# Layer 3: gate and up as a 2x2 block product with seven products, two batches at a time

### Which function is being tuned?

```python
HIDDEN = 512; INTER = 2048; SCALE = 64.0
x = fwht(x * SU_ug) / SCALE                          # fwht: Walsh-Hadamard transform
x_up = x @ W_up.T * (Wscale_ug[:INTER] * SCALE)
x_gate = x @ W_gate.T * (Wscale_ug[INTER:] * SCALE)
x = jax.nn.silu(x_gate) * x_up
x = fwht(x * SU_dp) / SCALE
x = x @ W_down.T * (Wscale_dp * SCALE)
```

### What was edited?

Gate and up of one t are the two rows of a 2x2 block matrix (A11, A12 over A21, A22), whose columns are the two halves of the 512 inputs. Two batches side by side are the other matrix: column 1 (B11, B21) is the first batch, column 2 (B12, B22) the second. The four blocks of the result are made from seven products of sums of blocks instead of eight products of blocks. Each product is 2 x 3 matmuls of 128x512. The weight sums (`mix`) are made on VectorE from the loaded weights, the input sums T1 to T4 once for each pair of batches. The partial products are joined in PSUM, on ScalarE (`seed`) and on VectorE (`second_sum` to `sooner_up`).

The order of the work is new as well: the first two batches run through all 8 chunks, then the other two, which makes 16 steps (n) of two groups (t = 0, 1). The first step alone keeps the plain products. The 8 downs of the step before stand between a step's two groups, except in steps 7 and 15, where they follow both. Inputs of batches 2 and 3 are made in steps 2 to 7. Weights are loaded and split in both passes. Gate and up have PSUM banks 0 to 3, the downs banks 4 to 6, and bank 7 is for the inputs. Cut to its core:

```diff
-WCOLS = 2 * GU + DN
+BLOCK = 2 * P
+S2, A11, S1, S4, S3, A12, A22 = range(7)
+A21 = S1
+B11, B21, B22, T3, T2, T1, T4 = range(7)
+B12 = 7
+SUMS_AS_MADE = (T1, T2, T3, T4)
+FIRST_RENEWED, RENEWED = (T2, T1, T4, T3), (T2, B11, T1, B22, T3, B21, T4)
+RAW = 7 * BLOCK
...
+    def sum_of(self, eng, q, kind):
+
+        a, b, op = {T1: (B12, B11, ALU.subtract), T2: (B22, T1, ALU.subtract), T3: (B22, B12, ALU.subtract), T4: (B21, T2, ALU.subtract)}[kind]
+        if kind == T1:
+            eng.wait_ge(*self.E("zraw").at(CT * (2 * q + 2) - 1))
+        else:
+            eng.wait_ge(*self.E("sum_of_z").at(4 * q + SUMS_AS_MADE.index(kind) - 1))
+        eng.tensor_tensor(self.whole[kind], self.whole[a], self.whole[b], op).then_inc(*self.E("sum_of_z").inc)
...
+            def seed(n, t):
+                g = of(n, t)
+                eng.wait_ge(*part_done("p6", g))
+                if g:
+                    eng.wait_ge(*E("h0").at(2 * ((g - 1) // 2 + 1) + (g - 1) % 2))
+                eng.activation(u2, banks[first_bank(g)], ACT.Copy).then_inc(*E("seed").inc)
+
+            def product(bank, t, w, z, first=True):
+
+                n = 0
+                for k in range(2):
+                    rows = slice(w * BLOCK + k * P, w * BLOCK + (k + 1) * P)
+                    cols = slice(k * TIME, (k + 1) * TIME)
+                    for part, of_z in ((wh, zh), (wh, zl), (wl, zh)):
+                        done = eng.matmul(bank, part[t][:, rows], of_z[:, z, cols], start=first and n == 0, stop=n == 5, skip_group_check=not first)
+                        n += 1
+                return done
...
+            def group(n, t):
+
+                g = of(n, t)
+                near, far = banks[first_bank(g)], banks[2 - first_bank(g)]
+                def renewed(kind):
+                    if t == 0 and (n == NCHUNK or n == 1 and kind in SUMS_AS_MADE):
+                        eng.wait_ge(*inp.E("low").at(inp.nth(n // NCHUNK, kind)))
+
+                eng.wait_ge(*w_lo[t].at(2 * n))
+                if g == 0:
+                    eng.wait_ge(*inp.E("zraw").at(2 * CT - 1))
+                    eng.wait_ge(*inp.E("z_low").at(2 * CT - 1))
+                else:
+                    eng.wait_ge(*sum_done("u4", g - 1))
+                renewed(T2)
+                product(near, t, S2, T2).then_inc(*E("part").inc)
+                if g:
+                    eng.wait_ge(*silu_done((g - 1) // 2 + 1, 0, (g - 1) % 2))
+                renewed(B11)
+                product(banks[1], t, A11, B11).then_inc(*E("part").inc)
+                if g:
+                    eng.wait_ge(*sum_done("c12", g - 1))
+                renewed(T1)
+                product(far, t, S1, T1).then_inc(*E("part").inc)
+                eng.wait_ge(*E("seed").at(g))
+                renewed(B22)
+                product(near, t, S4, B22).then_inc(*E("part").inc)
+                eng.wait_ge(*w_lo[t].at(2 * n + 1))
+                if g:
+                    eng.wait_ge(*sum_done("c21", g - 1))
+                renewed(T3)
+                product(banks[3], t, S3, T3).then_inc(*E("part").inc)
+                renewed(B21)
+                eng.wait_ge(*sum_done("u2", g))
+                product(banks[1], t, A12, B21, first=False).then_inc(*E("part").inc)
+                eng.wait_ge(*sum_done("c22", g))
+                renewed(T4)
+                product(banks[3], t, A22, T4, first=False).then_inc(*E("part").inc)
+
+            def down(n, b, o):
+                j = 8 * n + CT * b + o
+                high, low = down_parts(n)
...
+                k = 0
                 for t in range(HT):
+                    rows = slice(t * CH + o * P, t * CH + (o + 1) * P)
+                    for w, h in ((high, hh), (high, hl), (low, hh)):
+                        last = eng.matmul(banks[4 + j % DOWN_BANKS], w[:, rows], h[b][t], start=k == 0, stop=k == 3 * HT - 1)
+                        k += 1
+                last.then_inc(*E("down").inc)
...
+                    down(0, b, o)
+                group(1, b)
+            for n in range(2, N):
+                group(n, 0)
+                if n in SWAPPED:
+                    group(n, 1)
+                for b in range(2):
+                    for o in range(CT):
+                        down(n - 1, b, o)
+                        if n == 3 and b == 1:
+                            if o == 0:
+                                eng.wait_ge(*E("h1").at(1))
+                            inp.cols_of_tile(eng, 2, o)
+                        if n == 5 and b == 0:
+                            inp.turn(eng, 2, o)
+                        if n == 5 and b == 1:
+                            inp.cols_of_tile(eng, 3, o)
+                        if n == 6 and b == 1:
+                            inp.turn(eng, 3, o)
+                if n not in SWAPPED:
+                    group(n, 1)
+            for b in range(2):
+                for o in range(CT):
+                    down(N - 1, b, o)
...
+            def mix(n, t):
+
+                slot = lambda k: start.raw[t][:, k * BLOCK:(k + 1) * BLOCK]
+                eng.wait_ge(*start.raw_in[t].at(2 * n + 1))
+                eng.tensor_tensor(slot(S3), slot(A11), slot(A21), ALU.subtract)
+                link(eng, eng.tensor_tensor(slot(S1), slot(A21), slot(A22), ALU.add), link.n)
+                link(eng, eng.tensor_tensor(slot(S2), slot(S1), slot(A11), ALU.subtract), link.n)
+                eng.tensor_tensor(slot(S4), slot(A12), slot(S2), ALU.subtract).then_inc(*E("mix").inc)
...
+            def second_sum(n, t):
+                g = of(n, t)
+                eng.wait_ge(*part_done("p1", g))
+                eng.wait_ge(*E("seed").at(g))
+                eng.tensor_tensor(u2, banks[1], u2, ALU.add).then_inc(*E("sum").inc)
+
+            def fourth_sum(n, t):
+                g = of(n, t)
+                eng.wait_ge(*sum_done("u2", g))
+                eng.wait_ge(*part_done("p5", g))
+                eng.tensor_tensor(u4, banks[2 - first_bank(g)], u2, ALU.add).then_inc(*E("sum").inc)
+
+            def later_gate(n, t):
+                g = of(n, t)
+                eng.wait_ge(*sum_done("u4", g))
+                eng.wait_ge(*part_done("p3", g))
+                eng.wait_ge(*E("hl1").at(2 * (n - 1) + t))
+                eng.tensor_tensor(hf[1][t], banks[first_bank(g)], u4, ALU.add).then_inc(*E("sum").inc)
+
+            def later_up(n, t):
+                g = of(n, t)
+                eng.wait_ge(*part_done("p7", g))
+                eng.tensor_tensor(u4, banks[3], u4, ALU.add).then_inc(*E("sum").inc)
+
+            def sooner_up(n, t):
+                g = of(n, t)
+                eng.wait_ge(*part_done("p4", g))
+                eng.tensor_tensor(u2, banks[3], u2, ALU.add).then_inc(*E("sum").inc)
...
+            for n in range(1, N):
                 for t in range(HT):
+                    second_sum(n, t)
+                    fourth_sum(n, t)
+                    if n + 1 < N:
+                        mix(n + 1, t)
+                    last = n == SWAPPED[0] and t == 1
+                    if last:
+                        inp.low_of(eng, 1, T2)
+                    later_gate(n, t)
+                    if last:
+                        inp.low_of(eng, 1, B11)
+                    later_up(n, t)
+                    if last:
+                        inp.low_of(eng, 1, T1)
+                    hidden(n, 1, t)
+                    sooner_up(n, t)
+                    hidden(n, 0, t)
+                    if n == 3 and t == 0:
+                        inp.weigh_second(eng, 2)
...
+                    if n == 6 and t == 1:
+                        inp.sum_of(eng, 1, T1)
+                        inp.sum_of(eng, 1, T2)
+                    if n == 7 and t == 0:
+                        inp.sum_of(eng, 1, T3)
+                        inp.sum_of(eng, 1, T4)
+                    if (t == 1) == (n in SWAPPED):
+                        for b in range(1 if n == 1 else 0, 2):
+                            for o in range(CT):
+                                add(n - 1, b, o)
...
+            for b in range(2):
+                for o in range(CT):
+                    add(N - 1, b, o)
```

More of the change, by code:

```diff
@@ L1590, in load_ratio @@
[L1590 to L1597, removed]
+        if i == 1:
+            eng.wait_ge(*self.gathered[TPB - 1].at(1))
+        elif i >= 2:
+            eng.wait_ge(*self.E("cols_of_y").at(CT * i + CT - 1))
@@ L1859, in _ @@
                     eng.wait_ge(*E("gate_up").at(NB - 1))
-                    start.load_weights(eng, 0)
+                    for t in range(HT):
+                        start.load_gate_up(eng, 0, t)
+                    start.load_down(eng, 0)
                 for n in block_of(j, 1, 1):
@@ new lines, in gated_ffn @@
+    N = 2 * NCHUNK
+    SWAPPED = (NCHUNK - 1, N - 1)
+    DOWN_BANKS = 3
+    PARTS, SUMS = ("p6", "p1", "p5", "p3", "p7", "p2", "p4"), ("u2", "u4", "c12", "c22", "c21")
+    of = lambda n, t: 2 * (n - 1) + t
```

(297 more changed lines are left out.)

478 lines of the change are left out of this document (253 added, 225 removed).

### What did one profiled run look like?

One profiled execution on the slowest core, in us unless ns is written; L12 is line 12 of the kernel. 1 busy time (PEld: TensorE's weight loads), 2 busy tenths in 40 slices (PEclk: granted clock), 3 DMA queues, 4 the chain that ended last, 5 costly groups with the idle time before them and its releaser, 6 DMA issues.

```text
span 1667.0 us, 19087 instructions
## 1 busy us (share of the span) xinstructions
PE 1456.6 (87%) x6123; PEld 926.7 (56%) x6156; DVE 1142.4 (69%) x1722; ACT 968.8 (58%) x1269; POOL 467.9 (28%) x434
## 2 busy tenths in 40 slices
PE   5676579998986799997689999678999999999999
PEld 2222234444442466664544444356788888888887
DVE  6899679999997899995877777976522222222223
ACT  5756499999995799996347787744321121221211
POOL 0000133544430222220044554453231331321211
PEclk9999799999997999998789999989999999999999
DMA  7866642222204998874845454562210110100002
GB/s 283 281 202 209 238 157 67 73 64 70 76 20 122 278 222 209 209 183 145 326 125 179 143 193 138 172 209 81 75 38 1 38 39 1 39 3 36 0 13 89
DMA packets 105493, 210.34 MB, mean 126 GB/s; under 512 B 11508, under 2 KB 28404, under 8 KB 101684
## 3 DMA queue, kind: packets, MB, share of 16 engines
q1 hardware_dynamic: 90500, 173.72, 30.5%
q0 software_dynamic: 14896, 35.40, 9.7%
HBM read 140.13 MB, written 52.17 MB: 115 GB/s over the span
## 4 chain that ended last, share of the span: by engine, by line
PE 46%; DVE 3%; DMA 2%; issue 1%; POOL 1%; ACT 1%; SPq 0%; DVEq 0%; POOLq 0%; ACTq 0%
PE ffn_po L2553 11%; PE ffn_pg L2533 10%; PE ffn_pu L2533 10%; PE moe_psum L1940 8%; PE moe_psum L1961 4%; PE moe_psum L1928 1%; PE moe_psum L1879 1%; PE moe_psum L1951 0%; DMA rows_of_z<-moe_zrow 0%; PE ffn_pg L1680 0%; PE ffn_pu L1680 0%; DVE up_front L1615 0%; DMA in_part<-expert_out,moe_source 0%; DVE up_front L1652 0%; PE ffn_po L1622 0%
## 5 line engine op out<-in xcount | busy, mean ns | idle before, releaser
L2618 DVE SCALAR_TENSOR_TENSOR up_front<-ffn_pu,ffn_up_scale,up_front 128x512 f32<-128x512 f32 x64 | 47.9, 750 | 279.2 <-PE ffn_pu L2533 271.8
L2462 ACT ACTIVATE up_front<-ffn_pg,ffn_gate_chunk 128x512 f32<-128x512 f32 x64 | 43.7, 688 | 313.3 <-PE ffn_pg L2533 313.3
L2506 POOL TENSOR_TENSOR ffn_hl<-up_front,ffn_hh 128x512 fp32r<-128x512 f32 x64 | 83.1, 1301 | 373.9 <-ACT ffn_hh L2469 373.9
L2628 DVE SCALAR_TENSOR_TENSOR x<-ffn_po,ffn_out_scale,x 128x512 f32<-128x512 f32 x128 | 95.5, 750 | 74.5 <-PE ffn_po L2553 74.5
L2553 PE MATMUL ffn_po<-ffn_hh,ffn_wh 128*128 128x512 f32 x256 | 101.7, 397 | 6.3 <-POOL ffn_hl L2506 6.3
L2533 PE MATMUL ffn_pg<-zhi,ffn_wh 128*128 128x512 f32 x256 | 102.6, 401 | 0.0
L2553 PE MATMUL ffn_po<-ffn_hh,ffn_wl 128*128 128x512 f32 x256 | 101.1, 395 | 0.0
L2533 PE MATMUL ffn_pu<-zhi,ffn_wh 128*128 128x512 f32 x256 | 101.0, 395 | 0.0
L2553 PE MATMUL ffn_po<-ffn_hl,ffn_wh 128*128 128x512 f32 x256 | 100.6, 393 | 0.0
L2533 PE MATMUL ffn_pg<-zhi,ffn_wl 128*128 128x512 f32 x256 | 100.4, 392 | 0.0
L2533 PE MATMUL ffn_pu<-zhi,ffn_wl 128*128 128x512 f32 x256 | 100.4, 392 | 0.0
(11 more groups left out here) (355 smaller groups left out, 3952.7 us busy)
## 6 DMA issues: line engine op xcount, KB each, us to landing
wkv_k<-in_fside SPq DMA_DIRECT2D x64, 256.0 KB, 4.4
ratio<-wkv_fn SPq DMA_DIRECT2D x64, 256.0 KB, 3.0
wkv_ek<-exp_k SPq DMA_DIRECT2D x48, 256.0 KB, 3.2
wkv_ekv<-exp_k_times_v SPq DMA_DIRECT2D x48, 256.0 KB, 4.1
expert_out<-moe_eo SPq DMA_DIRECT2D x39, 256.0 KB
up_front<-in_gated SPq DMA_DIRECT2D x8, 1024.0 KB, 5.0
x<-in_x SPq DMA_DIRECT2D x4, 1024.0 KB, 7.1
down_first_a<-in_down_raw SPq DMA_DIRECT2D x16, 256.0 KB, 2.8
```

Source lines behind the costliest of these rows:

```text
L2462: eng.activation(hf[t], p_g[t][:, :], ACT.Silu, scale=scale).then_inc(*E(f"silu{t}").inc)
L2506: eng.tensor_tensor(hl[t][slot % 2][:, :], hf[t], hh[t][slot % 2][:, :].bitcast(F32), ALU.subtract).then_inc(*E(f"hl{t}").inc)
L2618: eng.scalar_tensor_tensor(hf[t], p_u[t][:, :], scale, hf[t], ALU.mult, ALU.mult).then_inc(*E(f"h{t}").inc)
L2628: eng.scalar_tensor_tensor(x[:, o, :], p_o[:, o, :], out_s[:, o:o + 1], x[:, o, :], ALU.mult, ALU.add).then_inc(*E("x").inc)
```

### What were the times without the change?

| what | value |
|---|---|
| time, median of 3 (range) | 1668.29 us (1666.85 to 1668.76) |
| span of the profiled execution | 1667.0 us |
| TensorE busy over the span | 1456.6 us (87%) |
| VectorE / ScalarE / GpSimd busy | 1142.4 / 968.8 / 467.9 us |
| TensorE busy from 1240 to 1640 us | 400.00 of 400.00 us |
| VectorE / ScalarE / GpSimd busy there | 110.79 / 74.63 / 98.10 us |

### What happened to the run time?

Slower: a run takes 5.4% more time than it did.

| kernel | median of the executions | ratio to before (95% interval) | span of the profiled execution |
|---|---|---|---|
| before | 1668.53 us | 1 | 1667.0 us |
| after | 1760.01 us (1751.14 to 1766.53) | 1.0541 (1.0501 to 1.0581) | 1749.3 us |

What follows compares the result with a forecast made beforehand. The prediction took TensorE to bound the layer where the change acts. From 1668 us it took 41 for matmuls and 6 at the start, and added 10 for waits: 1631 us, range 1619 to 1650.

Steps and rivals of the forecast that it cites:

- The matmuls: Gate and up on TensorE: 6 of 48 matmuls fewer in each of 30 groups, 180 matmuls or 41.2 us less.
- VectorE's time for the sums: VectorE's sums, weight sums and products need about 19 us of a 30.2 us step, so ordinary groups run almost without a gap.
- a chain of sums that is too long: Rival in the follow-ups: VectorE's sums outlast a 9.6 us group with four PSUM banks, whatever GpSimd does; no chance given.
- The strongest way to a slower time: Sums in sequence through few PSUM banks: 1.8 us wait in all 30 groups, 54 us, giving 1675 us; chance of slower 0.06.
- Waits with input work and the start: Groups with input work or step 7's split renewal wait about 1 us each, 10 us together; the start gains 6 us.

### Why was the prediction wrong?

The prediction was 1631 us (1619 to 1650), by four steps: 41 us less matmul work, 19 us of VectorE work in each step of 30 us so that groups run almost without a gap, 10 us of waits in the groups with input work, 6 us gained at the start. Measured were 1760.0 us, against 1668.5 before.

**The matmuls.** This step held, but for a small widening of their distance told below. With GpSimd's subtractions of the weights taken out, a step of two groups and 8 downs took 30.7 us, where 132 matmuls were forecast at 30.2 and two steps of before took 33.0 us.

**VectorE's time for the sums.** This is the step that failed, and what it left out is the main cause of the slowdown. It took each 256-wide weight sum at 0.35 us, half of 0.684 us for a 512-wide one that nothing held (682 to 686 ns in all 8 cases; a 256-wide one takes 0.42 us by itself), and concluded that ordinary groups run almost without a gap. As VectorE's own work the 19 us were right: 18.6 us in a step of 30.7 us, once GpSimd no longer subtracted the weights. The conclusion was not. In the change the first two of the four sums took 1.81 and 1.20 us on average, since GpSimd was subtracting the high part from the weights at the time. GpSimd's subtraction, which reads two SBUF tiles, takes 2.0 us at the median for 768 columns and 2.5 us for 1024, and a VectorE instruction with two SBUF operands that begins meanwhile stands until it ends: all 42 weight sums that began within a GpSimd subtraction ended 0.28 to 0.29 us after it. VectorE sums with one operand in PSUM took 0.69 us at most, 30 times out of 30, of which 29 lay beside a GpSimd subtraction. The weight sums stand right ahead of the sum for the up block of the second batch, which the seventh product needs, so TensorE waited in 27 of 30 groups, 59.8 us in all; with 24.3 us for late adds to x and some smaller ones its waits grew from 10.0 to 89.7 us, where 10 us more had been forecast, and about 25 us more were lost at its lower clock level after waits. That this is the cause, and not a chain of sums that is too long, was shown by taking the subtractions of the weights from GpSimd (ScalarE wrote a copy of the weights in their place) while VectorE's program stayed as it was: the four sums took 0.42 us each, the waits for the up block fell to 13.5 us, those for the adds to 4.0 us, and the time to 1662.8 us, 97 us less than the change. With all work kept and the subtractions cut into pieces of 256 columns it fell to 1708.3 us; with the weight sums on GpSimd, to 1692.6 us. In that last version a step of the second pass took 30.7 us as well. Neither of the two that keep all work came below the time before.

The Trainium skill states this in "SBUF — State Buffer", section "Who interferes with whom": "A DVE instruction with two SBUF inputs contends with a GpSimd instruction that reads SBUF", while a VectorE instruction with at most one SBUF input, outside the 2-port perf modes, does not. By the section "SBUF: two separate sides" of the same page of the Trainium skill, whichever of the two starts first gets the shared pair of ports for its whole instruction and the other fully blocks. The trace agrees: beside GpSimd a sum of two SBUF tiles took 2.20 us for 0.42, and a sum with PSUM never more than 0.69 us. It agrees on the other order too: GpSimd's 512-wide subtraction, 1.30 us at the median, took up to 2.26 us where a VectorE instruction with two SBUF operands was under way before it.

The sign of it was there to be read in the trace before: VectorE's weighing of the gathered rows, 128x512 products with two SBUF operands, took 2.74 us for four of them from 1126.68 us on, with no GpSimd arithmetic beside them, and 4.62 us for four from 1160.38 us on, beside two GpSimd subtractions (1160.15 to 1163.12 us):

```profile
1126.68 2.74 DVE L1615 SCALAR_TENSOR_TENSOR up_front<-in_part,moe_weight,up_front 128x512 f32<-128x512 f32 x4
1160.38 4.62 DVE L1615 SCALAR_TENSOR_TENSOR up_front<-ffn_wl,moe_weight,up_front 128x512 f32<-128x512 f32 x4
1160.15 2.97 POOL L2506 TENSOR_TENSOR ffn_hl<-up_front,ffn_hh 128x512 fp32r<-128x512 f32 x2 [15.73 <-ACT ffn_hh L2469]
```

The prediction compared how full each engine was (19 us of VectorE and less of GpSimd in 30 us, which would both have fitted), and not which instructions run at the same time.

**The strongest way to a slower time.** The prediction named a wait of 1.8 us at the end of every group, 54 us together and 1675 us in all, because the chain of sums would be too long for the PSUM banks. The place and the size of this wait were near (59.8 us in 27 groups), but that is luck: the cause is refuted, since the same chain fits once GpSimd does not hold it. Most of the 85 us from there to 1760 us were not in it: the late adds to x (24.3 us), the lower clock level (25 us more than before) and the wider distance of matmuls, and the gain at the start that did not come.

**Waits with input work and the start.** Both were too hopeful even without the collision. In the version in which GpSimd does not subtract the weights, TensorE still waited about 20 us after 1160 us (where 10 were forecast), 6.0 us of them in step 8 for weights whose load is issued right behind that of the down weights, and lost some 7 us more than before at the lower clock level (14.3 for 7.6). At the start, from 1100 to 1160 us, TensorE was busy 51.1 us of 60 in it, just as before the change, so the 6 us were not gained. A third piece was not foreseen: the distance of matmuls at the higher level was 0.2324 us for 0.2290, 7 us over some 2000 matmuls. Together these are about 30 of the 32 us between 1631 and 1663 us; the account is rough, as the profiled execution of that version took 1668 us. Why matmuls lie 1.5% further apart stays open.

### What carries over to other kernels?

An engine's free time is not enough to place new work: for VectorE and GpSimd one also has to ask which of their instructions will run at the same time, and which of them read two SBUF operands. Where a change puts such VectorE instructions ahead of something that TensorE waits for, look at what GpSimd does in that stretch, and keep one operand in PSUM, give the GpSimd work to ScalarE where it can do it (here shown only with plain copies in place of the subtractions), or cut it into short pieces. Moving the VectorE instructions to GpSimd freed the way to the up block here and held the next ones with two SBUF operands.

### What was not expected of the hardware?

A 128x256 sum of 0.42 us took up to 2.61 us beside GpSimd: it began 0.15 us after a GpSimd subtraction of 2.48 us and ended 0.28 us after it, so nearly the whole GpSimd instruction was added to it. A wait of TensorE of 6.81 us was followed by matmuls 0.43 us apart, so that the delay was paid on TensorE once more. GpSimd pieces of 256 columns and VectorE sums of 256 columns took turns: all four sums were held for 0.2 to 0.5 us each on average.
